# Ten of a lookup table's choices made inside the layer that uses the table, with three gate banks

### What is the reference?

```python
# layer 1 ffn: one vector, four dependent steps (K_STEPS = 4)
for _ in range(4):
    t = layer_norm(thought, pn_gamma, pn_beta)
    t = gelu(t @ d1_w + d1_b)
    thought = thought + (t @ d2_w + d2_b)
...
# layer 2 attention: 16 heads of width 16, causal, 64 context rows
# layer 2 ffn (INTER = 688)
gate = x @ lut[gate_idx].T ;  up = x @ lut[up_idx].T
out = (silu(gate) * up) @ lut[down_idx].T
```

### What was edited?

Ten choices and four leaves are now made in the table layer, behind its first five gate products. The four shares of each thought step become (2,2), (1,1), (2,2), (2,3) instead of (3,3), (1,1), (4,4), (2,3); the last step's last share was (0,3) and is (2,3). The three shares of layer 2's attention that hold choices were 3, 4 and 5 choices (number 52 to 63 of the table, counted from one) and are 3, 4 and 5 (number 42 to 53). ACT's shares there were 0, 2, 4 and 0 leaves and are 1, 3, 4 and 6; the last of them stands behind the copy of tile 0's attention output. The table layer begins when the six chunks with gate and up weights are chosen, and waits for all nine before its down product. Its gate/up groups use three PSUM banks in place of four; the mask uses two in place of three.

```diff
@@ -270,7 +270,9 @@
-    table_banks = (ps_x[0], ps_x[1], ps_s[1])
+    def table_bank(i):
+        return ps_x[1] if i < CHUNKS - 2 and i % 2 == 0 else ps_s[1]
@@ -278,6 +280,7 @@
     quad = (*ps_s, *ps_x)
+    triple = (ps_s[0], *ps_x)
@@ -298,10 +301,13 @@
-    SHARES = [(0, 5), (2, 2), (3, 3), (3, 4)] + [(3, 4), (2, 4)] + [(3, 3), (1, 1), (4, 4), (2, 3)] * THOUGHTS
-    SHARES[-1] = (0, 3)
-    SHARES += [(0, 0), (3, 2), (4, 4)]
+    SHARES = [(0, 5), (2, 2), (3, 3), (3, 4)] + [(3, 4), (2, 4)] + [(2, 2), (1, 1), (2, 2), (2, 3)] * THOUGHTS
+    SHARES += [(0, 1), (3, 3), (4, 4), (5, 6)]
+    BEHIND = 5
+    SHARES += [(2, 2), (2, 2), (2, 0), (2, 0)]
     SHARES.append(tuple(n - sum(c[k] for c in SHARES) for k, n in enumerate((7 * CHUNKS, 8 * CHUNKS))))
+    FIRST_CHUNKS = -(-GU // BANK)
@@ -970,12 +976,12 @@
-                if i >= 4:
-                    pe.wait_ge(gu_h, i - 3)
+                if i >= 3:
+                    pe.wait_ge(gu_h, i - 2)
...
-                        ins = pe.matmul(quad[i % 4][0:r, j * P:(j + 1) * P], w_gu[j][:, k, n * P:n * P + r],
+                        ins = pe.matmul(triple[i % 3][0:r, j * P:(j + 1) * P], w_gu[j][:, k, n * P:n * P + r],
@@ -988,13 +994,14 @@
             turned = turn_tokens(1)
-            pe.wait_ge(chosen, 7 * CHUNKS)
+            pe.wait_ge(chosen, 7 * FIRST_CHUNKS)
...
             for i in range(IC, IC + 2):
                 gate_up(i)
+            pe.wait_ge(chosen, 7 * CHUNKS)
             down(1)
@@ -1352,7 +1358,9 @@
-            act.activation(sg4[0:r, i % 4, :], quad[i % 4][0:r, 0:P], ACT.Silu).then_inc(gu_silu, 1)
+            act.activation(sg4[0:r, i % 4, :], triple[i % 3][0:r, 0:P], ACT.Silu).then_inc(gu_silu, 1)
+            if i < BEHIND:
+                share()
@@ -1489,9 +1497,11 @@
-                word = table_banks[i % 3][:, 0:n].bitcast(I32)
+                word = table_bank(i)[:, 0:n].bitcast(I32)
...
                 dve.wait_ge(bits_ready, i + 1)
+                if i == CHUNKS - 1:
+                    dve.wait_ge(chosen, 7 * i)
@@ -1819,8 +1828,10 @@
-            dve.tensor_tensor(f2_hT[0:r, n, t * P:(t + 1) * P], sg4[0:r, i % 4, :], quad[i % 4][0:r, P:2 * P], ALU.mult)\
+            dve.tensor_tensor(f2_hT[0:r, n, t * P:(t + 1) * P], sg4[0:r, i % 4, :], triple[i % 3][0:r, P:2 * P], ALU.mult)\
                 .then_inc(gu_h, 1)
+            if i < BEHIND:
+                share()
```

More of the change, by code:

```diff
@@ L299, in _program @@
     LEAF_AFTER = (-6, -7, -7, -7, -6, -2, -2, 0)
-    SHARES = [(0, 5), (2, 2), (3, 3), (3, 4)] + [(3, 4), (2, 4)] + [(3, 3), (1, 1), (4, 4), (2, 3)] * THOUGHTS
-    SHARES[-1] = (0, 3)
-    SHARES += [(0, 0), (3, 2), (4, 4)]
+    SHARES = [(0, 5), (2, 2), (3, 3), (3, 4)] + [(3, 4), (2, 4)] + [(2, 2), (1, 1), (2, 2), (2, 3)] * THOUGHTS
+    SHARES += [(0, 1), (3, 3), (4, 4), (5, 6)]
+    BEHIND = 5
+    SHARES += [(2, 2), (2, 2), (2, 0), (2, 0)]
     SHARES.append(tuple(n - sum(c[k] for c in SHARES) for k, n in enumerate((7 * CHUNKS, 8 * CHUNKS))))
+    FIRST_CHUNKS = -(-GU // BANK)
+    assert sum(c[0] for c in SHARES[:-BEHIND]) >= 7 * FIRST_CHUNKS
     for k in range(len(SHARES)):
@@ L1346, in _ @@
         share()
-        assert next(table, None) is None
         def table_gate(i):
@@ L1490, in table_choices @@
                 n = at.stop - at.start
-                word = table_banks[i % 3][:, 0:n].bitcast(I32)
-                mask = table_banks[i % 3][:, 0:n].bitcast(U8).rearrange("p (n b) -> p n b", b=BITS)
+                word = table_bank(i)[:, 0:n].bitcast(I32)
+                mask = table_bank(i)[:, 0:n].bitcast(U8).rearrange("p (n b) -> p n b", b=BITS)
                 dve.wait_ge(bits_ready, i + 1)
+                if i == CHUNKS - 1:
+                    dve.wait_ge(chosen, 7 * i)
                 st.did(dve.tensor_scalar(word, idx[:, at], 0x01010101, None, ALU.bitwise_and))
```

### What does the profiler show before the change?

How to read it: one execution, slowest core, us unless ns; L and a number is a source line. 1 busy time by engine, 2 the same in 40 slices (tenths; PEclk the granted TensorE clock), 3 DMA queues, 4 the chain that set the end, 5 groups by cost and what they waited for, 6 DMA issues and landing times.

```text
span 277.9 us, 4520 instructions; the slowest of 8 cores (277.4 to 277.9 us)
## 1 busy us (share of the span) xinstructions
PE 256.5 (92%) x1698; PEld 201.7 (73%) x1698; DVE 171.1 (62%) x434; ACT 149.0 (54%) x266; POOL 62.2 (22%) x83
## 2 busy tenths in 40 slices
PE   7899999888997989999999999999978998999995
PEld 6778667546887965578998799986558773765654
DVE  3170359897575756874877987697974147652320
ACT  0434545977445555676967979865344132343431
POOL 1061335752140010525011011032230001510000
DMA  6999999998279579340021000212940000000001
GB/s 145 311 318 335 340 295 216 284 320 259 84 205 226 179 237 276 96 149 0 2 70 32 1 4 0 79 74 64 330 119 2 0 0 0 0 2 0 0 1 38
DMA packets 7063, 35.38 MB, mean 127 GB/s; under 512 B 1313, under 2 KB 2593, under 8 KB 4674
## 3 DMA queue, kind: packets, MB, share of 16 engines
q1 hardware_dynamic: 7042, 35.10, 43.0%
HBM read 34.84 MB, written 0.26 MB: 126 GB/s over the span
## 4 chain that ended last, share of the span: by engine, by line
PE 63%; DVE 17%; ACT 9%; issue 6%; POOL 4%; DVEq 0%; POOLq 0%; ACTq 0%
PE ps_out L825 9%; PE ps_out L638 6%; PE ps_piece L648 4%; PE ps_piece L590 3%; PE ps_extra L657 3%; PE ps_score L1022 3%; PE ps_out L1041 3%; PE ps_piece L564 3%; PE ps_extra L1022 2%; POOL arena_d L415 2%; PE ps_score L978 2%; PE ps_score L763 2%; PE ps_score L685 2%; PE ps_extra L978 2%; PE ps_piece L669 1%
## 5 line engine op out<-in xcount | busy, mean ns | idle before, releaser
L400 POOL TENSOR_TENSOR rstd<-var_eps,neghalf 128x1 f32<-128x1 f32 x20 | 11.5, 576 | 80.8 <-DVE var_eps L1421 78.9
L415 POOL TENSOR_TENSOR arena_d<-arena_d 96x512 f32<-96x512 f32 x16 | 20.2, 1268 | 30.9 <-DVE arena_d L1567 30.9
L406 POOL TENSOR_TENSOR attn_at<-attn_at,srec 128x512 f32<-128x512 f32 (+1 forms) x16 | 15.6, 987 | 30.4 <-DVE srec L1458 30.4
L1565 DVE TENSOR_TENSOR arena_d<-ps_extra,arena_d 96x512 f32<-96x512 f32 x16 | 10.9, 681 | 16.2 <-PE ps_extra L657 15.8
L1084 ACT ACTIVATE arena_d<-ps_piece 128x512 f32<-128x512 f32 (+1 forms) x20 | 10.1, 504 | 19.0 <-PE ps_piece L669 8.2
L1160 ACT ACTIVATE arena_a<-arena_a,first,lut_step 128x512 f32<-128x512 uint8 (+1 forms) x27 | 19.5, 773 | 0.0
L1160 ACT ACTIVATE values_at<-arena_a,first,lut_step 128x512 f32<-128x512 uint8 (+1 forms) x24 | 17.3, 759 | 0.2
L1150 ACT ACTIVATE attn_at<-attn_at 128x512 f32<-128x512 f32 (+2 forms) x20 | 10.8, 542 | 12.2 <-DVE attn_at L1451 12.2
L825 PE MATMUL ps_out<-th_rhs,arena_c 128*128 128x128 f32 x128 | 16.3, 279 | 0.4 <-DVEq L1675 0.4
L648 PE MATMUL ps_piece<-xnT,arena_a 128*128 128x256 f32 x64 | 15.4, 386 | 1.2 <-ACT c L1084 0.7
L590 PE MATMUL ps_piece<-ranks,arena_b 128*128 128x128 f32 (+1 forms) x128 | 15.3, 274 | 0.9 <-ACT ranks L1084 0.5
(11 more groups left out here) (265 smaller groups left out, 605.4 us busy)
## 6 DMA issues: line engine op xcount, KB each, us to landing
arena_b<-in_a_kcq SPq DMA_DIRECT2D x2, 2304.0 KB, 24.4
arena_b<-in_a_wq SPq DMA_DIRECT2D x4, 1024.0 KB, 7.6
arena_a<-in_a_q SPq DMA_DIRECT2D x8, 448.0 KB, 13.9
arena_b<-in_f_gu SPq DMA_DIRECT2D x1, 2304.0 KB, 9.1
arena_a<-in_f_idx SPq DMA_DIRECT2D x1, 2144.0 KB, 10.4
arena_b<-in_a_wo SPq DMA_DIRECT2D x1, 2048.0 KB, 24.6
wo_first<-in_a_wo SPq DMA_DIRECT2D x2, 1024.0 KB, 17.8
arena_b<-in_a_wo SPq DMA_DIRECT2D x2, 1024.0 KB, 6.6
```

The costliest lines, as they stand in the source:

```text
L400: pool.tensor_tensor(rstd[:, t:t + 1], var_eps[:, t:t + 1], neghalf[:, 0:1], ALU.pow).then_inc(rstd_ready, 1)
L406: pool.tensor_tensor(a3, a3, srec[:, i, since:until].unsqueeze(2).broadcast_to([P, until - since, L]), ALU.mult)\
L415: pool.tensor_tensor(rot[:, h % ROTS], prod_cos[:, h % 2], prod_sin[:, h % 2], ALU.add).then_inc(rotated, 1)
```

### How long did it take before?

| what | value |
|---|---|
| median time | 280.15 us |
| the profiled execution's time | 279.73 us |
| its span on the slowest core | 277.9 us (277.4 to 277.9 over the cores) |
| granted TensorE clock | 0.999 to 1.0 of full on every core |
| PE busy | 256.5 us (92%) |
| DVE busy | 171.1 us (62%) |
| ACT busy | 149.0 us (54%) |
| chain that ended last | PE 63%, DVE 17%, ACT 9%, issue 6%, POOL 4% |

### Did it help?

The kernel now needs 2.2% more time.

The changed kernel takes 286.73 us (median of 4 runs, 286.1 to 287.01), the kernel before 280.08 us beside it: a ratio of 1.0225 with an interval of 1.0192 to 1.0259. In a later job 286.43 us stand against 279.82, ratio 1.0233 (1.0207 to 1.0259). Executions in which some cores of one die ran at a lower granted clock are left out of medians and ratios, and as on the chip of the first two experiments every execution of the kernel before was like that (287.1 us there), those two are read from stretches of the trace and not from their times.

What follows compares the result with a forecast made beforehand. The prediction took PE to bound the thought layer and the last share's wait as the large term: -0.4 + 4.5 + 0.5 = +4.6 us, plus 0.5 us for the clock, gave 285.3 us, range 283.0 to 288.0.

Steps and rivals of the forecast that it cites:

- The thought layer is bound by PE: Thought layer: PE's products stand almost back to back, so taking ten choices away gives only about 0.4 us.
- the strongest way to the other side: Thought layer bound by DVE's choices: 0.6 us each, 6 us for ten, ending at 279 us; no chance of its own.
- Wide masks and choices in the attention: Layer 2's attention: 512-column choices and two 0.69 us masks add 0.7 us ahead of the gated output, 0.1 next share.
- The last share waits for ACT's leaf: End of layer 2's attention: choice 53 waits for leaf 64, delaying tile 1's addition; PE's turn +4.5 us, shifts included.
- Choices and three banks in the table layer: Table layer: choices delay the multiplies and PE waits for them with three banks, an estimated +0.5 us.
- The clock was put in with 0.5 us: Ahead of the table layer: PE idle over three microseconds might lower the granted clock from 1.0; 0.5 us put in.

Runs made afterwards that it cites:

- the first two experiments: Changed kernel with choice 53 moved behind the table layer's first multiply, 291.47 us; changed kernel with 24 unread products between tile 0's output product and tile 1's turn, 292.6 us.

### Why was the prediction right, and which terms were too small?

The forecast was 285.3 us in a range of 283.0 to 288.0; the kernel took 286.7 us against 280.1. The main cause of the loss is a wait that the new dealing of the work puts just ahead of the table layer. The last choice ahead of the addition of tile 1's attention output needs a leaf that ACT makes only behind tile 0's output copy. So DVE stood for 2.80 us and PE for 3.40 us, and the first gate product started 3.87 us later behind tile 0's output product than before. While PE stood idle its clock fell to 0.50, which cost 1.6 to 2.0 us (the kernel's time with and without the fall, by means and by medians of three executions; 0.2 of the 3.87 us is part of it). Two runs show that this is cause enough, and nearly all of it. With the table layer as changed, the thought layer's shares as before and only two choices left in layer 2's attention, the kernel took 280.2 us against 279.8 before; its table layer took 0.95 us more than before up to the first down product, and the attention 0.67 less up to its first row maximum. The kernel before, with nothing but such a wait put in (0.5 us longer on PE than the changed kernel's), took 286.6 to 287.0 us.

Point by point:

- The thought layer is bound by PE, so that ten choices fewer give only 0.4 us there. Right: from the first to the third step's products it took 0.47 us less. So the strongest way to the other side, 6 us won by ten choices taken off DVE, did not come: DVE now waited for PE (1.25 us at the end of the second step, none before), and PE's own work did not shrink.
- Wide masks and choices in the attention cost 0.8 us. Right: 0.83 us up to the first gated output (0.7 was forecast), 0.01 in the share behind it (0.1).
- The last share waits for ACT's leaf, and tile 1's turn comes 4.5 us later, the 0.8 included. Right: the turn started 3.56 us later behind tile 0's output product, which with the 0.83 makes 4.4 us; to the first gate product it is 4.7, mostly because the turn itself ran at the low clock. One thing was not seen: the same share holds ACT. With one choice moved behind the first gate multiply, DVE and the turn were on time, and PE then waited 2.08 us for ACT's copy, behind six leaves. Mending DVE's side alone brought back 2.27 of the 3.87 us.
- Choices and three banks in the table layer cost 0.5 us. Too small: at full clock the stretch from first gate product to first down product took 9.17 us with the idle time filled and 9.39 us with the thought layer's old shares ahead, 0.7 to 0.95 over the 8.44 of before. No run separates the choices from the banks.
- The clock was put in with 0.5 us, as a chance. It fell on every core. With 13 products that nobody reads in PE's idle time it stayed at 1.00, and the kernel took 284.4 us instead of 286.4. The three banks are not what brought it down, as it fell with four banks too, in the kernel before with the wait put in. This term, too small by 1.1 to 1.5 us, is about the whole distance from 285.3 to 286.7.

The two terms in the table layer overlap. On core 0 the stretch grew by 1.80 us with both, and by 0.73 with choices and banks alone, by 1.59 with the clock alone. That DVE's choices use the time in which PE is slow is the likely reason; no run isolates it.

The Trainium skill, "TensorE: Matmul & The Clock Gate", section "HAM oscillation — how this bites in real kernels", describes products that start at the half rate because PE waited ahead of them. The trace agrees: eight matmuls took 2.05 us at 0.50 behind 3.40 us of waiting, and 1.13 us with the wait filled.

The Trainium skill, "DVE: scalar operands, raw-bit mode, write accounting and state across instructions", section "Flops that outlive an instruction", says that the DVE's queue is one in-order queue. The trace agrees: tile 1's output product ended at 205.97, and its addition started at 210.74, behind the choice that had waited.

### What carries over to other kernels?

Work moved off one stage moves everything dealt out behind it: look where each displaced piece lands and which signal it waits for, before looking at the stage that receives the surplus. Here that stage cost under 1 us at full clock, and what was displaced ahead of it over 5. In the program order of every engine, filler work belongs behind the short operations that the bounding engine waits for; and an idle time on PE is to be priced with the slower matmuls that may follow it.

### What was not expected of the hardware?

An fp32 product of 128 columns stands as two matmuls in the trace and took 0.23 us (24 of them 5.52 us, 13 of them 3.06 us). And the clock did not fall alike on all cores: with one choice moved behind the first gate multiply, every core had about 1.44 us of PE work in the 3.5 us ahead of the gate products and no gap over 2.1 us there, and yet core 0 ran the first of them at 0.50 and core 6 at 1.00 in the same execution. The mean clocks of that execution were 0.965 to 0.981, also on core 6 (0.980), so that it does not show by itself what brought the clock down.
